# A long-convolution stage: the order of transposes, normalisation and convolution units

## The chip, the cores and the metric

The kernel runs on one core of a Trainium2 chip. The metric is the device time of one execution in microseconds (us), as the median of several runs. Before the change it is 1728.33 us, the median of 3 runs from 1726.06 to 1730.02 us.

## The reference

The reference is a two-layer decoder on x of 16 x 128 x 256 (batch, time, model width). The change lies in one part of its second layer, the long convolution. Its keys and values are both the context `ctx_2048`, its query is the normalised x, and a head is 8 rows wide:

```python
kv = jnp.einsum('bhil,bhjl->bijhl', k_, v_)
kv_f = jnp.fft.rfft(kv, n=fft_size)
kernel_f = jnp.fft.rfft(ssm_kernel, n=fft_size)
y = jnp.fft.irfft(kv_f * kernel_f, n=fft_size)[..., :L]
out = y + kv * D[None, None, None, :, None]
out = jnp.einsum('bijhl,bhil->bjhl', out, q_)
...
x = x + _L1_xattn_ref(ctx_2048, ctx_2048, _layernorm(x, axis=-1), L1_xattn_ssm_kernel, L1_xattn_D, 8)
```

For each of 16 heads, every pair (i, j) of the head's 8 rows is multiplied, convolved in time with the head's filter, and weighed with row i of the query; the sum over i is row j of the output. Since k and v are the same, only 36 of the 64 pairs are computed.

## The kernel before, in words

The kernel is a sequence of stages with a barrier of all engines between them. `stage_long_conv` takes the output `YT` of the stage before it (a state-space scan), adds it to `X`, normalises `X`, computes the convolution and leaves its result in `YT` for the next stage, `norm5`, which begins with transposes of `YT`. The context `CT` and the filters (`toeplitz`, one 128 x 256 matrix a head) are in SBUF already; the stage issues no DMA. The batch of 16 is worked in 4 quarters of 4 rows.

Every engine has its own program, in an order written out by hand, and runs it in that order; semaphores tie them together. The steps are:

- `turn_back(h)`, h = 0 to 7, on TensorE: four transposes of `YT` into one of two banks. `update(h)` on VectorE adds them to `X` and takes statistics; `aggregate(g)` ends the statistics of quarter g. `turn_back(h)` waits until the add of `update(h-2)` is done.
- `normalise(g)` on ScalarE (L1704): eleven small and medium activations that make `xn`, the normalised quarter g, in all 4 batch rows.
- `pair_up(q)` on GpSimd (L1622, 14 products) and `square(q)` on ScalarE (L1735, 2 squares): the 36 products of quarter q in `kv`. Before the change, as after it, GpSimd makes quarters 0, 1 and 2 first, then weighs steps 0 and 1, then makes quarter 3.
- `convolve(unit)` on TensorE (L1678), 64 units, one for each quarter and head: three matmuls in the program, six in the trace, into one of 4 banks. It waits for the quarter's products and for `keep(unit - 4)`.
- `keep(unit)` on ScalarE (L1721): copies the bank back into `kv`.
- `turn_query(k)` on TensorE (L1667) and `keep_query(k)` on ScalarE (L1728), k = 0 to 7, a quarter and a half of the width each: four transposes of `xn`, copied to `XT`.
- Step k of the weighing, k = 0 to 7 (quarter k // 2, half k % 2): VectorE multiplies the main diagonal of the pairs and those above it with the query (8 products, L1643), GpSimd those below it (7 products, L1643); then VectorE sums all 64 (one reduce, L1785). Both wait until all 16 units of the quarter are kept and `keep_query(k)` is done; the reduce of step k waits for GpSimd's step k, and GpSimd's step k for the reduce of step k - 2.

Before the change, TensorE runs `turn_back` 0 to 5, `convolve(0)`, `turn_back(6)`, `convolve(1)`, `turn_back(7)`, `convolve(2)`, and then `in_order`, with `turn_query` 0 to 3 after units 4, 6, 8 and 10. ScalarE runs `square(0)`, `normalise(0)`, `square(1)`, `normalise(1)`, `square(2)`, `square(3)`, `keep(0)`, `normalise(2)`, `keep(1)`, `normalise(3)`, `keep(2)`, and then `in_order`. In quarters 2 and 3 the `turn_query` steps follow the units of heads 8 and 13.

Of the kernel before, what the change touches and what calls it, by code (L numbers as in the profile page):

```python
# [20 lines left out]
CH = D // P  # L21
NG = 4
# [7 lines left out]
def wait(eng, sem, value):  # L30

    if not (isinstance(value, int) and value <= 0):
        eng.wait_ge(sem, value)
# [1556 lines left out]
def stage_long_conv(nc, toeplitz, XT, X, CT, YT, ident, eps):  # L1590

    HD = 8
    HEADS = T // HD
    PAIRS = HD * (HD + 1) // 2
    QB = GB
    QUARTERS = NB // QB
    STEPS = CH * QUARTERS
    UNITS = QUARTERS * HEADS
    HALVES = NB // 2
    TABLES = "natural_log_exp_and_others"  # L1600
    at = [d * HD - d * (d - 1) // 2 for d in range(HD)]
    with ExitStack() as ctx:
# [32 lines left out]
        def query_bank(k):  # L1635

            return turn_bank[(k + 2) % 4]
# [5 lines left out]
            return eng.tensor_tensor(diagonal, kv_rows[c][:, rows, at[d]:at[d] + HD - d],  # L1643
                                     x[:, :, query:HD - d + query], ALU.mult)

        def in_order(convolve, query):

            for quarter in range(QUARTERS):
                first = {4: 0, 6: 1, 8: 2, 10: 3} if quarter == 0 else {8: 2 * quarter, 13: 2 * quarter + 1}
                for h in range(3 if quarter == 0 else 0, HEADS):  # L1650
                    convolve(quarter * HEADS + h)
                    if h in first and (quarter == 0 or quarter > 1):
                        query(first[h])

        with nc.Block() as block:

            @block.tensor
            def _(pe):
                def turn_back(h):
                    wait(pe, added, h - 1)  # L1660
                    for i in range(2):
                        for c in range(CH):
                            last = nc.tensor.transpose(turn_bank[h % 2][:, i * D + c * P:i * D + (c + 1) * P],
                                                       YT[:, c, 2 * h + i, :], ident[:, :])
                    last.then_inc(y_turned, 1)

                def turn_query(k):  # L1667
                    c, quarter = k % CH, k // CH
                    pe.wait_ge(normed, GB * (quarter + 1))
                    pe.wait_ge(added, HALVES)  # L1670
                    wait(pe, query_old, k - 3)
                    wait(pe, q_kept, k - 3)
                    for b in range(QB):
                        last = nc.tensor.transpose(query_bank(k)[:, b * T:(b + 1) * T],
                                                   xn[:, QB * quarter + b, c * P:(c + 1) * P], ident[:, :])
                    last.then_inc(q_turned, 1)

                def convolve(unit):  # L1678
                    quarter, h = unit // HEADS, unit % HEADS
                    pe.wait_ge(paired[quarter], 1)  # L1680
                    pe.wait_ge(squared, CH * (quarter + 1))
                    wait(pe, kept, unit - 3)
                    here = slice(QB * quarter, QB * quarter + QB)
                    out = bank[unit % 4]
                    low_half, high_half = kv[:, 0, here, h, :], kv[:, 1, here, h, :]
                    nc.tensor.matmul(out[:, 0, :], toeplitz[:, h, 0:P], low_half, start=True, stop=True)
                    nc.tensor.matmul(out[:, 1, :], toeplitz[:, h, P:D], low_half, start=True, stop=False)
                    nc.tensor.matmul(out[:, 1, :], toeplitz[:, h, 0:P], high_half, start=False,
                                     stop=True).then_inc(made, 1)

                for h in range(6):
                    turn_back(h)
                convolve(0)
                turn_back(6)
                convolve(1)
                turn_back(7)
                convolve(2)
                in_order(convolve, turn_query)

            @block.scalar  # L1700
            def _(act):
                nc.scalar.preload_act_table_set(TABLES)

                def normalise(g):  # L1704
                    part = slice(GB * g, GB * g + GB)
                    act.wait_ge(aggregated, GB * (g + 1))
                    nc.scalar.activation(lg[:, part], mv[:, part, 1], ACT.Ln, bias=eps[:, :]).then_inc(logged, 1)
                    act.wait_ge(logged, g + 1)
                    nc.scalar.activation(sd[:, part], lg[:, part], ACT.Exp, scale=-0.5).then_inc(rooted, 1)
                    nc.scalar.activation(away[:, part], mv[:, part, 0], ACT.Copy, scale=-1.0).then_inc(rooted, 1)  # L1710
                    act.wait_ge(rooted, 2 * (g + 1))
                    for t in range(GB * g, GB * g + GB):
                        nc.scalar.activation(low[:, t:t + 1], away[:, t:t + 1], ACT.Identity,
                                             scale=sd[:, t:t + 1]).then_inc(lowered, 1)
                    act.wait_ge(lowered, GB * (g + 1))
                    for b in range(GB):
                        t = GB * g + b
                        nc.scalar.activation(xn[:, t, :], X[:, t, :], ACT.Identity, bias=low[:, t:t + 1],
                                             scale=sd[:, t:t + 1]).then_inc(normed, 1)

                def keep(unit):  # L1721
                    quarter, h = unit // HEADS, unit % HEADS
                    act.wait_ge(made, unit + 1)
                    nc.scalar.activation(kv[:, :, QB * quarter:QB * quarter + QB, h, :],
                                         bank[unit % 4][:, :, :].rearrange("p c (b n) -> p c b n", b=QB),
                                         ACT.Copy).then_inc(kept, 1)

                def keep_query(k):  # L1728
                    c, quarter = k % CH, k // CH
                    act.wait_ge(q_turned, k + 1)  # L1730
                    nc.scalar.activation(XT[:, c, QB * quarter:QB * quarter + QB, :],
                                         query_bank(k)[:, :].rearrange("p (b t) -> p b t", b=QB),
                                         ACT.Copy).then_inc(q_kept, 1)

                def square(quarter):  # L1735
                    rows = slice(quarter * QB * HEADS, (quarter + 1) * QB * HEADS)
                    for c in range(CH):
                        nc.scalar.activation(kv_rows[c][:, rows, 0:HD], ct_rows[c][:, rows, :],
                                             ACT.Square).then_inc(squared, 1)

                square(0)
                normalise(0)
                square(1)
                normalise(1)
                square(2)
                square(3)
                keep(0)
                normalise(2)
                keep(1)
                normalise(3)  # L1750
                keep(2)
                in_order(keep, keep_query)

            @block.vector
            def _(dve):
# [19 lines left out]
                for k in range(STEPS):  # L1775
                    c, rows, units = step_of(k)
                    dve.wait_ge(kept, units)
                    dve.wait_ge(q_kept, k + 1)
                    x = query_bank(k)[:, :].rearrange("p (r i) -> p r i", i=HD)
                    for d in range(HD):  # L1780
                        last = weigh(nc.vector, k, c, rows, d, 0, x)
                    last.then_inc(query_old, 1)
                    dve.wait_ge(query_old, k + 1)
                    dve.wait_ge(query_new, k + 1)
                    nc.vector.tensor_reduce(yt_rows[c][:, rows, :], weighed[:, k % 2, :, :, :], AX.X,  # L1785
                                            ALU.add).then_inc(summed, 1)

            @block.gpsimd
            def _(pool):
                for quarter in range(QUARTERS - 1):  # L1790
                    pair_up(nc.gpsimd, quarter)
                for k in range(STEPS):
                    if k == CH:
                        pair_up(nc.gpsimd, QUARTERS - 1)
                    c, rows, units = step_of(k)
                    pool.wait_ge(kept, units)
                    pool.wait_ge(q_kept, k + 1)
                    wait(pool, summed, k - 1)
                    for d in range(1, HD):
                        last = weigh(nc.gpsimd, k, c, rows, d, d, xt_rows[c][:, rows, :])  # L1800
                    last.then_inc(query_new, 1)

# [562 lines left out]
```

## Time and profile before

| | us |
|---|---|
| median of 3 runs | 1728.33 |
| lowest and highest run | 1726.06, 1730.02 |
| profiled execution, its own time | 1726.62 |
| its span | 1724.8 |
| long-convolution stage in it, first matmul to end of the last reduce | 1120.27 to 1227.21 |

In the rows below, a start is in us from the beginning of the span. A line of the timeline can hold several instructions of one kind in a row (x14); its second number is then the time from the start of the first to the end of the last. The brackets give the idle time of the engine just ahead and what ended it.

### The profile page before, as it was taken

To read this page: it belongs to the slowest core of one execution; us is meant where nothing else is said; L and a number is where in the kernel's file an instruction comes from. 1 tells how busy PE (TensorE), PEld (TensorE's weight loads), DVE (VectorE), ACT (ScalarE), POOL (GpSimd) and SP (SyncE) were. 2 spreads that over 40 slices of the span, in tenths; PEclk is the share of its full clock that TensorE was granted. 3 is DMA by queue.
4 is the path that set the end of the run, shared out by engine and by line. 5 is a ranking of instruction groups with operands and counts; after the bars stand their busy time and mean duration, and the time that the engine had idled before them with its cause. 6 is when DMAs were issued, how large, how long until landed. Compare 5 with 4: busy or idle time off the path is not lost. (4 is left out here: it accounts for less than half of the span.)

```text
span 1724.8 us, 21359 instructions
## 1 busy us (share of the span) xinstructions
PE 1389.6 (81%) x6808; PEld 1054.6 (61%) x6808; DVE 992.1 (58%) x1472; ACT 765.9 (44%) x1680; POOL 674.0 (39%) x608
## 2 busy tenths in 40 slices
PE   3899999999998455405668888776289999999997
PEld 3788888888887222104322333276267888888886
DVE  5344444444443687887479999749944333333333
ACT  3344343444443566786455555473143332333221
POOL 2323332332310231270266776488324343434332
PEclk8999999999998686858789999988589999999999
DMA  6320022020000200000100000000110101010001
GB/s 191 78 50 27 24 50 41 8 49 0 0 0 0 89 0 1 0 0 0 63 1 1 0 1 0 1 1 1 50 51 1 51 0 50 1 50 0 0 0 49
DMA packets 36296, 42.17 MB, mean 24 GB/s; under 512 B 4880, under 2 KB 32448, under 8 KB 35968
## 3 DMA queue, kind: packets, MB, share of 16 engines
q1 hardware_dynamic: 36224, 41.30, 8.6%
q8 instruction: 34, 0.56, 0.1%
q14 instruction: 38, 0.31, 0.1%
HBM read 39.19 MB, written 2.10 MB: 24 GB/s over the span
## 5 line engine op out<-in xcount | busy, mean ns | idle before, releaser
L2119 POOL TENSOR_TENSOR moe_hidden_rest<-moe_hidden,moe_hidden_head 128x512 fp32r<-128x512 f32 x100 | 129.8, 1298 | 278.9 <-ACT moe_hidden_head L2060 278.9
L357 POOL TENSOR_TENSOR attn_probs<-attn_probs,attn_inverse_sums 128x512 f32<-128x512 f32 x64 | 66.7, 1042 | 352.7 <-DVE attn_inverse_sums L511 352.7
L2233 DVE TENSOR_TENSOR moe_scaled<-moe_silu,moe_value_bank 128x512 f32<-128x512 f32 x88 | 60.6, 688 | 237.5 <-PE moe_value_bank L1959 234.7
L2084 ACT ACTIVATE moe_silu<-moe_gate_bank 128x512 f32<-128x512 f32 x100 | 59.8, 598 | 303.1 <-PE moe_gate_bank L1959 303.1
L1542 POOL TENSOR_TENSOR s_u<-s_dx,s_b_rows 128x1024 f32<-128x1024 f32 x64 | 150.7, 2356 | 67.5 <-ACT s_b_rows L1506 67.5
L1577 DVE TENSOR_TENSOR_SCAN s_h<-s_decay,s_u 128x1024 f32<-128x1024 f32 x64 | 146.1, 2283 | 7.5 <-ACT s_decay L1520 7.5
L1464 PE MATMUL s_y_bank<-s_hc,all_ident 128*128 128x512 f32 x256 | 128.8, 626 | 2.5 <-ACT s_y L1496 1.5
L555 ACT ACTIVATE attn_probs<-attn_s_bank,attn_neg_max 128x128 f32<-128x128 f32 x256 | 90.7, 366 | 66.9 <-DVE attn_neg_max L504 66.9
L528 ACT ACTIVATE attn_probs_turned<-attn_t_bank 128x512 f32<-128x512 f32 x64 | 38.2, 597 | 164.3 <-PE attn_t_bank L395 164.3
L497 DVE TENSOR_SCALAR attn_keys<-attn_k_bank,attn_bk 128x512 f32<-128x512 f32 x64 | 48.0, 751 | 73.5 <-PE attn_k_bank L376 73.5
L418 PE MATMUL attn_v_bank<-attn_weight_head,attn_xh 128*128 128x256 f32 x256 | 78.3, 306 | 5.9 <-PEq L69 5.9
L1520 ACT ACTIVATE s_decay<-s_delta,s_a 128x508 f32<-128x508 f32 x128 | 82.4, 680 | 1.2 <-DVE s_h L1577 1.2
L504 DVE TENSOR_REDUCE attn_neg_max<-attn_s_bank 128x4 f32<-128x512 f32 x64 | 44.3, 692 | 65.8 <-PE attn_s_bank L441 64.2
L1584 DVE TENSOR_TENSOR s_hc<-s_h,s_c_bank 128x1024 f32<-128x1024 f32 x64 | 78.2, 1221 | 5.5 <-DVE s_h L1577 3.5
L1957 PE MATMUL moe_gate_bank<-moe_xh,moe_weight_head 128*128 128x512 f32 x200 | 79.5, 397 | 1.6 <-issue 1.6
L1957 PE MATMUL moe_y_bank<-moe_hidden_head,moe_weight_head 128*128 128x512 f32 x200 | 79.0, 395 | 1.3 <-POOL moe_hidden_rest L2119 0.8
L1958 PE MATMUL moe_gate_bank<-moe_xh,moe_weight_rest 128*128 128x512 f32 x200 | 79.4, 397 | 0.0
L1959 PE MATMUL moe_y_bank<-moe_hidden_rest,moe_weight_head 128*128 128x512 f32 x200 | 78.8, 394 | 0.0
L1958 PE MATMUL moe_y_bank<-moe_hidden_head,moe_weight_rest 128*128 128x512 f32 x200 | 78.8, 394 | 0.0
L1959 PE MATMUL moe_gate_bank<-moe_xl,moe_weight_head 128*128 128x512 f32 x200 | 78.3, 392 | 0.0
L1957 PE MATMUL moe_value_bank<-moe_xh,moe_weight_head 128*128 128x512 f32 x200 | 78.3, 392 | 0.0
L1959 PE MATMUL moe_value_bank<-moe_xl,moe_weight_head 128*128 128x512 f32 x200 | 78.3, 391 | 0.0
(346 smaller groups left out, 3968.2 us busy)
## 6 DMA issues: line engine op xcount, KB each, us to landing
moe_raw<-in_moe_gate SPq DMA_DIRECT2D x5, 640.0 KB, 4.1
moe_raw<-in_moe_value SPq DMA_DIRECT2D x5, 640.0 KB, 5.2
moe_raw<-in_moe_down SPq DMA_DIRECT2D x5, 640.0 KB, 7.1
all_x<-in_x SPq DMA_DIRECT2D x4, 512.0 KB, 5.6
all_y<-in_ctx SPq DMA_DIRECT2D x1, 2048.0 KB, 12.5
attn_codes<-in_L_attn_wq_codes SPq DMA_DIRECT2D x8, 256.0 KB, 2.5
attn_scales<-in_L_attn_wq_scales SPq DMA_DIRECT2D x32, 64.0 KB, 3.4
attn_codes<-in_L_attn_wk_codes SPq DMA_DIRECT2D x8, 256.0 KB, 3.8
```

Of the source, the lines that this page charges most:

```text
L357: nc.gpsimd.tensor_tensor(PR[:, j, :, :], PR[:, j, :, :], RS[:, j, :].unsqueeze(2).to_broadcast([P, GB, T]), ALU.mult).then_inc(probs_made, 1)
L418: nc.tensor.matmul(v_bank[:, k * PW:(k + 1) * PW], XH[:, c, b, :], WH[:, w, 4 + c, :], start=c == 0, stop=False)
L555: last = nc.scalar.activation(PR[:, j, b, :], s_bank[:, b * T:(b + 1) * T], ACT.Exp, bias=NM[:, j, b:b + 1], accum_out=SM[:, j, b:b + 1])
L1464: last = nc.tensor.matmul(y_bank[:, c, :], ident[:, :], hc[:, n % 2, c, :], start=n == 0, stop=n == STATES - 1)
L1520: last = nc.scalar.activation(decay[k % 2][:, c, :].rearrange("p (b t) -> p b t", b=GB)[:, :, 1:T], delta[:, c, GB * g:GB * g + GB, 1:T], ...
L1542: nc.gpsimd.tensor_tensor(u[:, n % RING, :, :].rearrange("p c (b t) -> p c b t", b=GB), dx[:, :, GB * g:GB * g + GB, :], b_rows[:, k % (2 ...
L1577: nc.vector.tensor_tensor_scan(h[:, n % 2, :, :].rearrange("p c t -> p (c t)"), decay[k % 2][:, :, :].rearrange("p c t -> p (c t)"), u[:, ...
L1584: nc.vector.tensor_tensor(hc[:, n % 2, :, :], h[:, n % 2, :, :], c_bank[:, :].unsqueeze(1).to_broadcast([P, CH, GT]), ALU.mult).then_inc(w ...
L1957: nc.tensor.matmul(out, a_head, b_head, start=first, stop=False)
L1958: nc.tensor.matmul(out, a_rest, b_head, start=False, stop=False)
L1959: return nc.tensor.matmul(out, a_head, b_rest, start=False, stop=last)
L2119: nc.gpsimd.tensor_tensor(HL[:, r, :], hidden[:, r, :], HH[:, r, :].bitcast(F32), ALU.subtract).then_inc(hl_made, 1)
```

## The change

TensorE's order becomes: all eight `turn_back`, `turn_query(0)` and `turn_query(1)`, then the units in order; `turn_query(2)` and `turn_query(3)` follow unit 15. In quarters 2 and 3 nothing moves. The first two `turn_query` no longer wait for all eight adds (they write other banks than `turn_back` does).

ScalarE's order becomes: `square(0)`, `normalise(0)`, `square(1)`, `keep_query(0)`, `keep_query(1)`, then the keeps in order; `normalise(1)`, `(2)` and `(3)` follow the keep of head 7 in quarters 0, 1 and 2; `keep_query(2)` and `(3)` follow unit 15; `square(2)` and `square(3)` follow the last unit of quarters 0 and 1.

The range of diagonals on VectorE and GpSimd is now written with a function `shares`.

```diff
-        def in_order(convolve, query):
-
-            for quarter in range(QUARTERS):
-                first = {4: 0, 6: 1, 8: 2, 10: 3} if quarter == 0 else {8: 2 * quarter, 13: 2 * quarter + 1}
-                for h in range(3 if quarter == 0 else 0, HEADS):
-                    convolve(quarter * HEADS + h)
-                    if h in first and (quarter == 0 or quarter > 1):
-                        query(first[h])
+        def shares(k):
+
+            return 0, 1
...
-                    pe.wait_ge(added, HALVES)
+                    wait(pe, added, HALVES if k >= 2 else 0)
...
-                for h in range(6):
+                for h in range(HALVES):
                     turn_back(h)
-                convolve(0)
-                turn_back(6)
-                convolve(1)
-                turn_back(7)
-                convolve(2)
-                in_order(convolve, turn_query)
+                turn_query(0)
+                turn_query(1)
+                for unit in range(UNITS):
+                    quarter, h = unit // HEADS, unit % HEADS
+                    convolve(unit)
+                    if quarter == 0 and h == HEADS - 1:
+                        turn_query(2)
+                        turn_query(3)
+                    if quarter > 1 and h in (8, 13):
+                        turn_query(CH * quarter + (8, 13).index(h))
...
                 square(0)
                 normalise(0)
                 square(1)
-                normalise(1)
-                square(2)
-                square(3)
-                keep(0)
-                normalise(2)
-                keep(1)
-                normalise(3)
-                keep(2)
-                in_order(keep, keep_query)
+                keep_query(0)
+                keep_query(1)
+                for unit in range(UNITS):
+                    quarter, h = unit // HEADS, unit % HEADS
+                    keep(unit)
+                    if quarter < NG - 1 and h == HEADS // 2 - 1:
+                        normalise(quarter + 1)
+                    if quarter == 0 and h == HEADS - 1:
+                        keep_query(2)
+                        keep_query(3)
+                    if quarter < QUARTERS - 2 and h == HEADS - 1:
+                        square(quarter + 2)
+                    if quarter > 1 and h in (8, 13):
+                        keep_query(CH * quarter + (8, 13).index(h))
...
-                    for d in range(HD):
+                    for d in range(shares(k)[0], HD):
...
-                    for d in range(1, HD):
+                    for d in range(shares(k)[1], HD):
```

## Rows read from the trace of the kernel before

**Rows 1.** Waits in the stage, longest first: who waited for whom, us, times, longest.

```profile
DVE conv_weighed L1643 <- ACT conv_kv L1724: 18.4, 1, 18.4
...
POOL conv_weighed L1643 <- ACT conv_kv L1724: 7.2, 1, 7.2
...
DVE all_y L1785 <- POOL conv_weighed L1643: 3.0, 2, 2.0
```

**Rows 2.** Timeline of VectorE in the stage: start, us, operation.

```profile
1128.90 0.67 DVE L1759 TENSOR_TENSOR all_x<-all_x,conv_turn_bank 128x512 f32<-128x512 f32 x1
...
1154.64 4.41 DVE L1643 TENSOR_TENSOR conv_weighed<-conv_kv,conv_turn_bank 128x512 f32<-128x512 f32 x8 [18.38 <-ACT conv_kv L1724]
1160.04 4.42 DVE L1785 TENSOR_REDUCE all_y<-conv_weighed 128x512 f32<-128x4096 f32 x1 [0.99 <-POOL conv_weighed L1643]
...
1179.53 4.42 DVE L1785 TENSOR_REDUCE all_y<-conv_weighed 128x512 f32<-128x4096 f32 x1 [1.99 <-POOL conv_weighed L1643]
...
1209.91 4.26 DVE L1643 TENSOR_TENSOR conv_weighed<-conv_kv,conv_turn_bank 128x512 f32<-128x512 f32 x8
...
1222.79 4.42 DVE L1785 TENSOR_REDUCE all_y<-conv_weighed 128x512 f32<-128x4096 f32 x1
```

**Rows 3.** Timeline of GpSimd in the stage.

```profile
1120.26 27.22 POOL L1626 TENSOR_TENSOR conv_kv<-context 128x448 f32<-128x448 f32 x42 [17.99 <-POOLq L69]
1154.68 10.44 POOL L1643 TENSOR_TENSOR conv_weighed<-conv_kv,conv_xt 128x448 f32<-128x448 f32 x14 [7.21 <-ACT conv_kv L1724]
...
1174.16 15.65 POOL L1643 TENSOR_TENSOR conv_weighed<-conv_kv,conv_xt 128x448 f32<-128x448 f32 x21
```

**Rows 4.** Timeline of ScalarE in the stage.

```profile
1128.04 1.13 ACT L1738 ACTIVATE conv_kv<-context 128x512 f32<-128x512 f32 x2
...
1134.68 0.39 ACT L1724 ACTIVATE conv_kv<-conv_bank 128x288 f32<-128x288 f32 x1
...
1138.48 0.39 ACT L1724 ACTIVATE conv_kv<-conv_bank 128x288 f32<-128x288 f32 x1
...
1154.19 0.41 ACT L1724 ACTIVATE conv_kv<-conv_bank 128x288 f32<-128x288 f32 x1 [0.32 <-PE conv_bank L1688]
...
1165.95 0.41 ACT L1724 ACTIVATE conv_kv<-conv_bank 128x288 f32<-128x288 f32 x1 [0.32 <-PE conv_bank L1688]
```

**Rows 5.** Timeline of TensorE in the stage.

```profile
1129.42 0.85 PE L1686 MATMUL conv_bank<-conv_kv,conv_toeplitz 128*128 128x144 f32 x2 [2.28 <-POOL conv_kv L1626]
...
1139.01 0.48 PE L1686 MATMUL conv_bank<-conv_kv,conv_toeplitz 128*128 128x144 f32 x2 [2.05 <-ACT conv_kv L1724]
...
1142.82 0.82 PE L1686 MATMUL conv_bank<-conv_kv,conv_toeplitz 128*128 128x144 f32 x2 [2.83 <-ACT conv_kv L1724]
...
1144.39 1.06 PE L1674 MATMUL conv_turn_bank<-all_ident,conv_xn 128*128 128x128 f32 x4
1145.24 0.69 PE L1686 MATMUL conv_bank<-conv_kv,conv_toeplitz 128*128 128x144 f32 x2
...
1146.69 0.69 PE L1686 MATMUL conv_bank<-conv_kv,conv_toeplitz 128*128 128x144 f32 x2
```

**Rows 6.** Stretches: length, busy us (instructions) by engine, granted clock, DMA share, GB/s.

```profile
1122.00:1124.00 2.00, 1.74 (x9) 1.34 (x8) 1.97 (x5) 0.68 (x2) 2.00 (x4) 0.52 0.00 0
1124.00:1126.00 2.00, 0.90 (x7) 0.42 (x5) 1.93 (x9) 1.42 (x7) 2.00 (x4) 1.00 0.00 0
...
1129.40:1134.10 4.70, 4.68 (x20) 4.67 (x21) 2.74 (x10) 4.63 (x13) 4.70 (x8) 0.50 0.00 2
1134.10:1137.00 2.90, 2.87 (x24) 2.63 (x22) 1.82 (x7) 2.80 (x11) 2.90 (x5) 0.99 0.00 0
1137.00:1142.80 5.80, 0.97 (x6) 0.80 (x7) 0.00 (x0) 5.70 (x18) 5.80 (x10) 0.84 0.00 0
1142.80:1147.60 4.80, 4.78 (x20) 4.79 (x21) 0.00 (x0) 2.67 (x7) 4.67 (x8) 0.50 0.02 5
1147.60:1154.70 7.10, 7.10 (x60) 7.10 (x59) 0.06 (x1) 4.48 (x10) 0.02 (x1) 0.99 0.00 0
```

## The prediction, made before the changed kernel ran

> **What bounds the kernel now.** I read the list of waits of the stage first, since the change touches this stage alone. The longest wait between working engines is VectorE's, 18.4 us for the keeps of ScalarE, and GpSimd waits 7.2 us for the same thing [rows 1]. Then VectorE's timeline. The reader is to see two parts: up to 1154.64 VectorE idles, and from there it is a chain of eight weighings of about 4.3 us, each with a reduce of 4.42 us behind it, that ends the stage at 1222.79 + 4.42 = 1227.21 [rows 2]. In this chain it waits twice for GpSimd, 0.99 and 1.99 us; after the second, at 1179.53, it has no wait left. So the end is set by when that reduce, of step 2, can start. It is released by GpSimd, whose own timeline is: 42 pair products from 1120.26 to 1147.48, 7.2 us of idle, and from 1154.68 a row of work without a gap (steps 0 and 1 in 10.44 us, the products of quarter 3 until 1174.16, then step 2) [rows 3]. A step on GpSimd is 10.44 / 2 = 5.22 us, so step 2 ends at 1179.38, which is when the reduce starts. Therefore the chain is: keep of unit 15, GpSimd's first step at 1154.68, 24.85 us of GpSimd, VectorE to the end. The stage's end lies 1227.21 - 1154.68 = 72.53 us behind GpSimd's first step.
>
> Why is unit 15 late? ScalarE's timeline shows the keep of unit 0 at 1134.68 and that of unit 1 only 3.80 us later, with a normalisation between [rows 4]; unit 0 itself ran at 1129.42 [rows 5]. TensorE has four banks and stalls for those keeps, 2.05 us ahead of 1139.01 and 2.83 us ahead of 1142.82 [rows 5]. The table of stretches shows the second price: TensorE's granted clock is at its lower level (0.50, 1.2 GHz) from 1129.4 to 1134.1 and again, after those pauses, from 1142.8 to 1147.6 [rows 6]. A unit takes 1146.69 - 1145.24 = 1.45 us there [rows 5]; at the higher level (2.4 GHz) 16 units take 1165.95 - 1154.19 = 11.76 us, 0.735 us each [rows 4].
>
> **The start of the new order.** `turn_back(7)` needs the add of `update(5)`, which ends at 1128.90 + 0.67 = 1129.57 [rows 2]; with 0.06 us of hand-over (an estimate) it starts at 1129.63. Behind it stand two `turn_query`; their `xn` is ready, since ScalarE had done `normalise(0)` before its second pair of squares at 1128.04 [rows 4]. Four transposes at the lower clock take 1145.24 - 1144.39 = 0.85 us [rows 5], so the first unit starts at 1129.63 + 3 x 0.85 = 1132.18. That is 2.76 us later than before, and the products of quarter 0 (14 of 42, done when the first unit ran at 1129.42 [rows 3, 5]) are ready, so no wait is added.
>
> **The clock.** Twice in the rows the lower level ended after 4.7 to 4.8 us of unbroken TensorE work [rows 6]. In the new order the unbroken work begins with `turn_back(7)`, so I let the clock rise at 1129.63 + 4.70 = 1134.33. Until then 2.15 / 1.45 = 1.48 units are done.
>
> **Sixteen units.** Unit 7 ends at 1134.33 + 6.52 x 0.735 = 1139.12 and its keep starts there. `normalise(1)` now lies behind it: the next keep starts 3.80 us after it, at 1142.92. TensorE runs four units on, to 1134.33 + 10.52 x 0.735 = 1142.06, and then waits for the keep of unit 8; from the start of such a keep to the next unit it took 1139.01 - 1138.48 = 0.53 us [rows 4, 5]. So units 12 to 15 start at 1143.45, a stall of 1.4 us, and end at 1146.39; a keep is 0.41 us [rows 4]; quarter 0 is kept at 1146.8 in place of 1154.60.
>
> **What is late next.** GpSimd is still at its 42 products until 1147.48 [rows 3]. It becomes the limit, 0.7 us behind the keeps: its first step starts at 1147.48, 1154.68 - 1147.48 = 7.20 us earlier. VectorE, with its own first step at 1146.8 to 1151.2, waits for GpSimd's to 1152.7, as it waited 0.99 us before; for step 2 both orders wait for the same GpSimd row, and so the whole tail moves by 7.20 us. The 3.0 us of such waits [rows 1] stay.
>
> **What is moved and costs nothing by this count.** Each has its cover. `turn_query(2)` and `(3)`, now behind unit 15, hold unit 16 up by 2 x 0.44 us (half of 0.85, an estimate for the higher clock); their copies are wanted by step 2, 18.5 us later. `square(2)` and `(3)`, 1.13 us each [rows 4], are wanted 12 us or more after their new places. `normalise(2)` and `(3)` cost a stall of 1.4 us in quarters 1 and 2. Quarter 1 is then kept at 1146.4 + 0.9 + 11.76 + 1.4 + 0.5 = 1161.0, and VectorE's step 2 wants it at 1165.9: 4.9 us of cover. Quarter 3 needs products that GpSimd ends at 1167.0; 16 units and two transposes of a query more give about 1181, with `turn_query(7)` waiting for VectorE's step 3 1183.5, and step 6 wants them at 1202.7: 19 us of cover. If a cover were gone, what is over it would be added one for one. The `shares` edit gives the same two ranges as before (all 8 diagonals for VectorE, 7 for GpSimd): nothing. The dropped wait of the first two `turn_query` for all adds is needed by the order and adds no time. The stage issues no DMA, and no queue of SyncE is passed.
>
> **Sum.** -7.20 us on the profiled execution, 1726.62 to 1719.42. That execution lies 1.71 us under the median; the runs are compared by medians, so the forecast is 1728.33 - 7.20 = 1721.1.
>
> **Bounds of what the trace doesn't show.** It shows no stretch in which the transposes lead straight into the units. Best end: the clock is high all through; unit 15 is kept at about 1144.6, and GpSimd still binds, so the gain stays 7.20. Worst end: the clock is low for all 16 units; 1132.18 + 16 x 1.45 + 0.45 = 1155.8, 1.2 us later than before. I take the rise at 4.70 us, as both rows of it agree. The second unknown is the new pause of 1.4 us: a pause of 2.05 us left the unit behind it at the higher clock (0.48 us for two matmuls, against 0.69 at the lower [rows 5]), but two pauses with one unit between them ended at the lower one [rows 6]. One pause of 1.4 us is nearer to the first.
>
> **Rivals.**
> (a) *The clock binds in place of GpSimd.* If it falls at the pause, units 12 to 15 take 4 x 1.45 in place of 4 x 0.735, 2.86 us more: kept at 1149.7, a gain of 4.9 us, 1723.4. For it speaks the average of 0.84 between 1137.0 and 1142.8 [rows 6], against it the row at 1139.01.
> (b) *The clock starts to climb only with the units.* Then it rises at 1132.18 + 4.70 = 1136.88; 3.24 units are done by then, unit 7 ends at 1140.38, units 12 to 15 start at 1144.71, and quarter 0 is kept at 1148.1: a gain of 6.6 us, 1721.7; with the fall of (a) 1151.0, 3.7 us, 1724.6. Against it: from 1122 to 1124 TensorE ran transposes alone at 0.52, and from 1124 to 1126 it had 1.00 [rows 6], before the first unit. So transposes did raise the clock here.
> The Trainium skill (TensorE: Matmul & The Clock Gate, Part 4: PE-mode transpose) says that transpose mode doesn't bring the full clock on, as it doesn't count as busy work in the same way. By that rule the time would be that of (b); the row of 1124 to 1126 differs from it, so I give it little.
> (c) *The first quarter stays cold, or something else gates the first step:* no gain, 1728 to 1729.5. For it speaks that 9.5 us of the stage ran at 0.50; against it, that unbroken work ended both of these stretches.
> (d) *Slower: the pauses that the normalisations make in each of the first three quarters keep the clock low through all 64 units.* At 64 x 1.45 + 6 x 0.85 = 97.9 us the last unit is kept near 1230.6 (0.5 us for the keep), two steps of VectorE (2 x 8.68) follow, to 1248: 20.7 us later, 1749. It decides once the last unit comes after 1209.91, when step 6 started before [rows 2], a mean of (1209.91 - 1132.18 - 5.1) / 64 = 1.13 us a unit. Against it: 7 us behind 1147.6 at 0.99 [rows 6], and only one pause a quarter.
> (e) *The change doesn't do what it says:* for VectorE's diagonal that is so, as worked out; the forecast doesn't use it.
>
> **How the numbers follow.** Forecast with GpSimd as the limit: 0.60; (a): 0.16; (b): 0.07; (c): 0.13; (d): 0.04; (e) is in all of them. A measurement of this kernel can tell a change of about 0.2% from none, 3.5 us, that is under 1724.9. Forecast, (a) and (b) are faster, (c) the same, (d) slower: 0.83, 0.13, 0.04. The range goes from the lowest run with the whole gain, 1726.06 - 7.20 = 1718.9, to the highest with the smallest gain of (a) and (b) together, 1730.02 - 3.7 = 1726.3.
>
> **What would show it.** In the changed profile: first unit near 1132.2; keep of unit 15 near 1146.8; GpSimd's timeline with no gap between the 42 products and its first step; VectorE's first reduce released by GpSimd near 1152.7 and that of step 2 near 1172.3; stage end near 1220.0; and one granted-clock rise near 1134.3 with none lost at the pause near 1142. It is wrong if a gap stays in GpSimd's row at 1147.5, if the stretches show 0.50 behind 1142, or if steps 4 to 7 wait for ScalarE.

## The result, and the profile after

The changed kernel takes 1722.09 us (median of 6 runs, 1720.93 to 1723.83), the kernel before 1730.14 us beside it (median of 6, 1726.06 to 1731.86; the three earlier runs are among these six). The ratio is 0.9956, with a 95% interval from 0.9943 to 0.9970: 0.44% faster, some 7.6 us.

In the profiled execution of the changed kernel the stage begins at 1122.70 us, 2.44 us later than in that of before, through work ahead of the stage that the change doesn't touch. So the two are best compared from the start of GpSimd's first product. GpSimd's timeline, which answers to [rows 3]:

```profile
1122.70 27.22 POOL L1626 TENSOR_TENSOR conv_kv<-context 128x448 f32<-128x448 f32 x42 [18.00 <-POOLq L69]
1149.88 10.42 POOL L1643 TENSOR_TENSOR conv_weighed<-conv_kv,conv_xt 128x448 f32<-128x448 f32 x14
1160.25 9.14 POOL L1626 TENSOR_TENSOR conv_kv<-context 128x448 f32<-128x448 f32 x14
1169.32 15.62 POOL L1643 TENSOR_TENSOR conv_weighed<-conv_kv,conv_xt 128x448 f32<-128x448 f32 x21
```

The idle time of 7.21 us ahead of the first step is gone: GpSimd goes from its 42 products straight into step 0, 27.18 us after its start in place of 34.42. Each piece of work takes what it took before. VectorE's timeline, which answers to [rows 2]:

```profile
1149.32 4.42 DVE L1643 TENSOR_TENSOR conv_weighed<-conv_kv,conv_turn_bank 128x512 f32<-128x512 f32 x8 [12.77 <-ACT conv_kv L1723]
1155.24 4.42 DVE L1789 TENSOR_REDUCE all_y<-conv_weighed 128x512 f32<-128x4096 f32 x1 [1.50 <-POOL conv_weighed L1643]
...
1174.68 4.42 DVE L1789 TENSOR_REDUCE all_y<-conv_weighed 128x512 f32<-128x4096 f32 x1 [1.95 <-POOL conv_weighed L1643]
...
1217.98 4.42 DVE L1789 TENSOR_REDUCE all_y<-conv_weighed 128x512 f32<-128x4096 f32 x1
```

The two waits for GpSimd are still there (1.50 and 1.95 us, 0.99 and 1.99 before), and behind the second there is none. The stage ends at 1222.40, 99.70 us after GpSimd's start; before it was 1227.21 - 1120.26 = 106.95 us. That is 7.25 us, inside the interval of the result (0.30% to 0.57%, some 5.2 to 9.9 us). ScalarE's and TensorE's timelines show what stands in place of [rows 4] and [rows 5]:

```profile
1136.15 0.41 ACT L1723 ACTIVATE conv_kv<-conv_bank 128x288 f32<-128x288 f32 x1 [0.44 <-PE conv_bank L1683]
...
1141.30 0.41 ACT L1723 ACTIVATE conv_kv<-conv_bank 128x288 f32<-128x288 f32 x1 [0.33 <-PE conv_bank L1683]
...
1145.13 1.27 ACT L1723 ACTIVATE conv_kv<-conv_bank 128x288 f32<-128x288 f32 x4
...
1148.87 0.41 ACT L1723 ACTIVATE conv_kv<-conv_bank 128x288 f32<-128x288 f32 x1 [0.33 <-PE conv_bank L1683]
```

```profile
1133.17 1.92 PE L1669 MATMUL conv_turn_bank<-all_ident,conv_xn 128*128 128x128 f32 x8
1134.88 0.69 PE L1681 MATMUL conv_bank<-conv_kv,conv_toeplitz 128*128 128x144 f32 x2
...
1145.66 0.48 PE L1681 MATMUL conv_bank<-conv_kv,conv_toeplitz 128*128 128x144 f32 x2 [1.46 <-ACT conv_kv L1723]
```

The first keep comes 13.45 us after GpSimd's start (14.42 before), but the second follows it 0.74 us later, not 3.80. There is one pause of TensorE in the quarter, 1.46 us behind `normalise(1)`, and unit 15 is kept 26.58 us after the start in place of 34.34. The stretches, which answer to [rows 6]:

```profile
1124.00:1125.00 1.00, 1.00 (x6) 0.67 (x5) 0.97 (x3) 1.00 (x2) 1.00 (x2) 0.50 0.00 0
...
1134.00:1135.00 1.00, 1.00 (x7) 1.00 (x6) 0.99 (x3) 0.60 (x1) 1.00 (x3) 0.50 0.00 0
1135.00:1136.00 1.00, 1.00 (x8) 1.00 (x8) 0.97 (x3) 0.60 (x1) 1.00 (x3) 0.72 0.00 0
1136.00:1137.00 1.00, 1.00 (x10) 1.00 (x10) 0.52 (x5) 0.52 (x2) 1.00 (x2) 1.00 0.03 8
...
1144.00:1145.00 1.00, 0.20 (x2) 0.00 (x0) 0.00 (x0) 1.00 (x3) 1.00 (x3) 1.00 0.00 0
1145.00:1146.00 1.00, 0.34 (x3) 0.37 (x4) 0.00 (x0) 1.00 (x5) 1.00 (x3) 1.00 0.00 0
```

The granted clock rises once, near 1135.6, and keeps its higher level through the pause at 1144.

### The profile page after: what moved, and what is told of

Its sections match the earlier page's. It is cut to its first block and busy times, and to the rows that moved or that the text cites. A ratio compares the mean times of both kernels' runs of the same rounds, so it can differ in the third digit from the quotient of the medians.

```text
span 1719.9 us, 21356 instructions
## 1 busy us (share of the span) xinstructions
PE 1390.1 (81%) x6807; PEld 1051.5 (61%) x6808; DVE 995.2 (58%) x1472; ACT 763.9 (44%) x1680; POOL 672.9 (39%) x608
## 5 line engine op out<-in xcount | busy, mean ns | idle before, releaser
L1962 PE MATMUL moe_value_bank<-moe_xh,moe_weight_rest 128*128 128x512 f32 x200 | 78.3, 391 | 0.0
```

Of the source, the lines that this page charges most:

```text
L1962: nc.tensor.matmul(out, a_rest, b_head, start=False, stop=False)
```

## The experiments

The theory, called A in the expectations: the gain comes from ScalarE, whose normalisations and squares no longer stand ahead of and between the first keeps, and it is cut off at 7.2 us by GpSimd's 42 products. The rival, B: it comes from TensorE, whose start is now unbroken. "After the start" below means after GpSimd's first product of the stage, in the profile of each kernel. All kernels are the changed one with the edit shown; each ratio is against the kernel before, run beside it.

| kernel | ratio, 95% interval | unit 15 kept | GpSimd's first step | stage end |
|---|---|---|---|---|
| before | 1 | 34.34 | 34.42 | 106.95 |
| changed | 0.9956, 0.9943 to 0.9970 | 26.58 | 27.18 | 99.70 |
| scalar_order_back | 0.9996, 0.9985 to 1.0007 | 34.71 | 34.79 | 107.23 |
| tensor_order_back | 0.9955, 0.9941 to 0.9970 | 26.81 | 27.17 | 99.72 |
| all_products_first | 0.9996, 0.9986 to 1.0006 | 26.99 | 36.21 | 106.67 |
| last_products_late | 0.9936, 0.9920 to 0.9952 | 26.50 | 27.16 | 97.68 |
| adds_waited_for | 0.9974, 0.9959 to 0.9989 | 29.35 | 29.43 | 101.95 |
| diagonal_to_gpsimd | 0.9942, 0.9924 to 0.9960 | 26.72 | 27.20 | 96.06 |
| shared_products | 0.9999, 0.9985 to 1.0012 | 26.65 | 27.67 | 105.91 |
| late_and_diagonal | 0.9950, 0.9932 to 0.9967 | 26.70 | 27.20 | 94.73 |
| products_one_at_a_time | 0.9933, 0.9916 to 0.9950 | 26.74 | 26.82 | 94.74 |

The last three columns are us after the start, worked out from the timelines of ScalarE, GpSimd and VectorE as above, from one profiled execution of each kernel.

**scalar_order_back.** ScalarE's normalisations and squares go back to their old places, all together; which of them matters most was not tried. The copies of the queries stay where TensorE's new order wants them.

```diff
+                normalise(1)
+                square(2)
+                square(3)
                 keep_query(0)
                 keep_query(1)
...
                     keep(unit)
-                    if quarter < NG - 1 and h == HEADS // 2 - 1:
-                        normalise(quarter + 1)
+                    if unit < 2:
+                        normalise(unit + 2)
...
-                    if quarter < QUARTERS - 2 and h == HEADS - 1:
-                        square(quarter + 2)
```

> ScalarE's normalisations and squares go back ahead of and between the first keeps, as before the change; TensorE keeps the new order. Theory A (the gain comes from taking the normalisations out of the way of the first keeps): keep of unit 0 about 15.9 us after the first products of GpSimd start, then pauses of TensorE of about 3 us after units 4 and 5, the clock back at its lower level behind them, unit 15 kept near 34.3 us in place of 26.6; the whole gain is lost, ratio to before about 1.000 (0.998 to 1.002), some 7 us over the changed kernel. Theory B (the gain comes from doing the back transposes and the first queries first, so that TensorE's work is unbroken): most of the gain stays, ratio 0.996 to 0.998.

The ratio is 0.9996: the whole gain is gone, with TensorE's new order in place. TensorE's and GpSimd's timelines of this kernel:

```profile
1139.63 0.48 PE L1681 MATMUL conv_bank<-conv_kv,conv_toeplitz 128*128 128x144 f32 x2 [0.57 <-ACT conv_kv L1723]
...
1143.43 0.82 PE L1681 MATMUL conv_bank<-conv_kv,conv_toeplitz 128*128 128x144 f32 x2 [2.83 <-ACT conv_kv L1723]
...
1147.24 0.82 PE L1681 MATMUL conv_bank<-conv_kv,conv_toeplitz 128*128 128x144 f32 x2 [2.03 <-ACT conv_kv L1723]
```

```profile
1158.31 10.41 POOL L1643 TENSOR_TENSOR conv_weighed<-conv_kv,conv_xt 128x448 f32<-128x448 f32 x14 [7.60 <-ACT conv_kv L1723]
```

TensorE stalls for 0.57, 2.83 and 2.03 us, as it did before for 2.05 and 2.83; behind the last two the first two matmuls of a unit take 0.82 us (the lower clock; 0.48 behind the first), and GpSimd's gap of 7.60 us is back. Unit 15 is kept 8.13 us later than in the changed kernel: 3.97 us of that are the stalls (5.43 us in sum against 1.46), and most of the rest goes with the lower clock, as some five units at 1.45 us in place of 0.735 make 3.6 us (an estimate). Theory A stands, B falls.

**tensor_order_back.** TensorE's start is put back, while ScalarE's normalisations and squares keep their new places. Queries 0 and 1 follow units 4 and 6 again, and their copies on ScalarE with them (not in the lines below); queries 2 and 3 stay behind unit 15, and the dropped wait stays dropped.

```diff
-                for h in range(HALVES):
+                for h in range(6):
                     turn_back(h)
-                turn_query(0)
-                turn_query(1)
...
                     convolve(unit)
+                    if unit < 2:
+                        turn_back(6 + unit)
+                    if unit in (4, 6):
+                        turn_query((4, 6).index(unit))
```

> TensorE's start goes back to the order of before (unit 0 after six back transposes, the last two behind units 0 and 1, queries 0 and 1 behind units 4 and 6); ScalarE's normalisations stay put off. Theory A: the first unit starts 9.2 us after the products begin in place of 12.2, on the lower clock; unit 15 is kept near 26.9 us in place of 26.6, still ahead of the end of the 42 products at 27.2, so the time is that of the changed kernel, ratio to before 0.995 to 0.997. Theory B: unit 15 is kept several us later than 27.2 and the ratio is 0.998 to 1.000.

GpSimd's timeline of this kernel:

```profile
1121.23 27.23 POOL L1626 TENSOR_TENSOR conv_kv<-context 128x448 f32<-128x448 f32 x42 [18.00 <-POOLq L69]
1148.40 10.44 POOL L1643 TENSOR_TENSOR conv_weighed<-conv_kv,conv_xt 128x448 f32<-128x448 f32 x14
```

The ratio is 0.9955 and the stage is 99.72 us long, that of the changed kernel. Its first unit starts at 1130.38 - 1121.23 = 9.15 us after the start in place of 12.18, on the lower clock, and unit 15 is kept 26.81 us after it all the same. So doing all back transposes first is worth nothing by itself; it is only one of two orders that suit ScalarE's new one.

**all_products_first.** GpSimd makes all four quarters' products ahead of its first step.

```diff
-                for quarter in range(QUARTERS - 1):
+                for quarter in range(QUARTERS):
                     pair_up(nc.gpsimd, quarter)
...
-                    if k == CH:
-                        pair_up(nc.gpsimd, QUARTERS - 1)
```

> GpSimd makes the products of quarter 3 ahead of its first step too, 9.1 us more in front and 9.1 us less behind step 1. Theory A (GpSimd's 42 products set the start of the first step): the first step starts at 36.3 us in place of 27.2, the first reduce waits 9 us longer; the wait of 1.95 us ahead of the reduce of step 2 goes, so the tail moves by 9.0 - 1.95 = 7.0 us: about 1729, ratio to before 0.999 to 1.001. Rival (the keep of unit 15 sets it, or VectorE's own step): no change, ratio 0.9956.

GpSimd's and VectorE's timelines of this kernel:

```profile
1121.61 36.30 POOL L1626 TENSOR_TENSOR conv_kv<-context 128x448 f32<-128x448 f32 x56 [18.00 <-POOLq L69]
1157.82 15.60 POOL L1643 TENSOR_TENSOR conv_weighed<-conv_kv,conv_xt 128x448 f32<-128x448 f32 x21
```

```profile
1163.18 4.42 DVE L1789 TENSOR_REDUCE all_y<-conv_weighed 128x512 f32<-128x4096 f32 x1 [10.13 <-POOL conv_weighed L1643]
```

The first step starts 9.03 us later than in the changed kernel, the wait of 1.95 us goes, and the stage is 6.97 us longer, where 7.0 was expected; the ratio is 0.9996. Unit 15 is kept as early as ever, so GpSimd's products are what sets the start.

**last_products_late.** The other way round: the products of quarter 3 behind step 3.

```diff
-                    if k == CH:
+                    if k == 2 * CH:
                         pair_up(nc.gpsimd, QUARTERS - 1)
```

> GpSimd makes the products of quarter 3 behind its step 3 in place of step 1. Theory A: step 2 of GpSimd starts at the keep of unit 31, near 40.9 us, and ends near 46 us, so the reduce of step 2 no longer waits 1.95 us; the products of quarter 3 end near 60.5 us, 20 us ahead of step 6, and TensorE's last units lie further back but still ahead of it. 1.9 us under the changed kernel, ratio to before 0.9945. Rival (quarter 3 becomes late): steps 6 and 7 of VectorE wait for ScalarE, no gain or a loss.

The stage is 2.02 us shorter, and no reduce behind the first waits for GpSimd. The ratio is 0.9936; its interval overlaps with that of the changed kernel, so it is the stage length that speaks here, not the time. TensorE's last units come later, and GpSimd now waits 4.80 us for them in step 6, which no reduce waits for.

**adds_waited_for.** Queries 0 and 1 wait for all adds, as before.

```diff
-                    wait(pe, added, HALVES if k >= 2 else 0)
+                    wait(pe, added, HALVES)
```

> The changed kernel with one wait put back: queries 0 and 1 wait for all eight adds again. Theory A: the eighth add ends 12.65 us after the products begin, so unit 0 starts at 14.4 us in place of 12.2; unit 15 is kept at 28.8 us, or up to 31 us if the 2 us pause of TensorE delays its clock; the slack of 0.6 us to the end of the 42 products is used up and the rest is added: 1.6 to 3.8 us over the changed kernel, ratio to before 0.9965 to 0.998. Rival (the start of the units has cover): no change, ratio 0.9956.

GpSimd's timeline of this kernel:

```profile
1152.79 10.43 POOL L1643 TENSOR_TENSOR conv_weighed<-conv_kv,conv_xt 128x448 f32<-128x448 f32 x14 [2.22 <-ACT conv_kv L1723]
```

Unit 15 is kept 2.77 us later, GpSimd's step 0 then waits 2.22 us for it, and the stage is 2.25 us longer; the difference, 0.5 us, is about the slack that the keeps had (0.6 us). So with ScalarE out of the way the start of the units has next to no cover: the chain changes hands within a microsecond.

**diagonal_to_gpsimd.** The function `shares` gives the main diagonal of steps 4 to 7 to GpSimd.

```diff
-            return 0, 1
+            return (1, 0) if k >= 4 else (0, 1)
```

> From step 4 on, GpSimd takes the main diagonal in place of VectorE (the edit that the function of the shares allows). Theory A (VectorE's weighing and reduce are the whole chain behind step 2): each of four steps loses 1.09 us on VectorE, while GpSimd's 5.2 us become about 6.4, under the 7.6 of VectorE: 4.3 us under the changed kernel, ratio to before 0.993. Rival (GpSimd, which starts each of these steps only behind a reduce of VectorE, becomes the bound): VectorE waits for it ahead of the reduces, no gain.

VectorE's weighing falls from about 4.27 to 3.34 us and GpSimd's step grows from 5.21 to 6.43 us; GpSimd still idles ahead of each (1.3 to 1.9 us). The stage is 3.64 us shorter, a little under the 4.3 expected, as a step lost some 0.93 us and not the 1.09 us of the diagonal.

**shared_products.** VectorE, idle for 12.8 us ahead of its first step, makes the products of quarter 2.

```diff
-            return 0, 1
+            return (1, 0) if k >= 1 else (0, 1)
...
                     aggregate(g)
+                pair_up(nc.vector, 2)
...
-                for quarter in range(QUARTERS - 1):
+                for quarter in (0, 1, 3):
                     pair_up(nc.gpsimd, quarter)
...
-                    if k == CH:
-                        pair_up(nc.gpsimd, QUARTERS - 1)
```

> VectorE, idle for 12.8 us ahead of its first step, makes the products of quarter 2 there (about 8.7 us, from 13.8 to 22.5 us after the products begin); GpSimd makes those of quarters 0, 1 and 3 ahead of its first step and none later; GpSimd takes the main diagonal from step 1 on. Theory A: the first step of GpSimd still starts at 27.2 us, step 2 at the keep of unit 31 near 41 us, the wait of 1.95 us ahead of the reduce of step 2 goes and seven steps of VectorE lose 1.09 us each: stage end 90.9 us after the products begin in place of 99.7, 8.8 us under the changed kernel, 1713, ratio to before 0.9905. Rival (two engines that make products at the same time slow each other, or the last quarters' units come late): the 42 products of GpSimd take longer than 27.2 us, or VectorE waits for ScalarE in steps 4 to 7, and the gain is under 5 us.

This missed by 15 us: the stage is 105.91 us long in place of 90.9. VectorE's groups of instructions by line and shape (busy us, mean ns behind the bar), the first line from the stretch 1139 to 1147, the next two from 1154 to 1160, the last two from 1160 to 1169:

```profile
L1626 DVE TENSOR_TENSOR conv_kv<-context 128x448 f32<-128x448 f32 x1 | 13.7, 13654 | 0.0
...
L1626 DVE TENSOR_TENSOR conv_kv<-context 128x320 f32<-128x320 f32 x1 | 6.7, 6714 | 0.0
L1626 DVE TENSOR_TENSOR conv_kv<-context 128x384 f32<-128x384 f32 x1 | 5.2, 5208 | 0.0
...
L1626 DVE TENSOR_TENSOR conv_kv<-context 128x448 f32<-128x448 f32 x1 | 0.6, 610 | 0.0
L1626 DVE TENSOR_TENSOR conv_kv<-context 128x384 f32<-128x384 f32 x1 | 0.6, 597 | 0.0
```

And the two engines' timelines:

```profile
1125.91 27.71 POOL L1626 TENSOR_TENSOR conv_kv<-context 128x448 f32<-128x448 f32 x42 [18.00 <-POOLq L69]
1153.58 12.45 POOL L1643 TENSOR_TENSOR conv_weighed<-conv_kv,conv_xt 128x448 f32<-128x448 f32 x15
1177.85 6.46 POOL L1643 TENSOR_TENSOR conv_weighed<-conv_kv,conv_xt 128x512 f32<-128x512 f32 x8 [11.82 <-DVE all_y L1790]
```

```profile
1139.68 29.36 DVE L1626 TENSOR_TENSOR conv_kv<-context 128x448 f32<-128x448 f32 x14
1168.96 4.26 DVE L1643 TENSOR_TENSOR conv_weighed<-conv_kv,conv_turn_bank 128x512 f32<-128x512 f32 x8
```

One product of 128 x 448 took VectorE 13.65 us while GpSimd worked, and the same shape 0.61 us once GpSimd waited (from 1166). Three products took 25.6 us beside GpSimd, the eleven behind them 3.8 us in sum. GpSimd lost 0.5 us in 27.2. The expectation had taken VectorE's rate from weighings, whose one operand is in PSUM and which run beside GpSimd almost without loss (4.26 to 4.42 us against 4.22 in the changed kernel); these products have both operands in SBUF. The Trainium skill (GPSIMD Engine Reference, 8. Key points) says that GpSimd shares its SBUF interfaces with VectorE and that VectorE instructions with two SBUF inputs contend for them. The trace agrees, and shows that in this contention VectorE loses nearly everything.

**late_and_diagonal** and **products_one_at_a_time.** The first joins the two edits that gained (the first block). The second has these two and adds the second block, as a test of that reading: GpSimd makes two quarters only ahead of its first step, so that it idles while VectorE makes the products of quarter 2.

```diff
-            return 0, 1
+            return (1, 0) if k >= 4 else (0, 1)
...
-                    if k == CH:
+                    if k == 2 * CH:
                         pair_up(nc.gpsimd, QUARTERS - 1)
```

```diff
                     aggregate(g)
+                pair_up(nc.vector, 2)
...
-                for quarter in range(QUARTERS - 1):
+                for quarter in range(2):
                     pair_up(nc.gpsimd, quarter)
```

> The two edits that gained, together: the products of quarter 3 behind GpSimd's step 3, and the main diagonal to GpSimd from step 4 on. If they add up (GpSimd has the room in both places): the stage ends near 94.5 us after the products begin, against 99.7 in the changed kernel, 97.7 and 96.1 with one of them; ratio to before 0.9915 to 0.993. Rival (GpSimd, now with the products and the longer steps behind one another, becomes the bound in steps 4 to 7): VectorE waits for it by more than 1 us in sum, and the end is no better than 96.

> As the kernel with both edits, but VectorE makes the products of quarter 2 and GpSimd makes only quarters 0 and 1 ahead of its first step (until 18.2 us after the start), so that GpSimd idles while VectorE works. Theory C (VectorE's products of two SBUF operands are held up while GpSimd works): VectorE's first product ends only near 18.5 us, the others take 0.3 to 0.6 us each and end near 25 us, ahead of the keep of unit 15; stage end near 94.3 us. Rival (such a product is slow on VectorE whatever GpSimd does, 29.4 us for fourteen): they end near 43 us, VectorE's first step starts 16 us late, stage end near 110 us.

In the second kernel VectorE's fourteen products take 9.19 us in place of 29.36, and end at 1147.84, 3.8 us ahead of its first step. GpSimd's row and VectorE's:

```profile
1124.89 18.16 POOL L1626 TENSOR_TENSOR conv_kv<-context 128x448 f32<-128x448 f32 x28 [18.00 <-POOLq L69]
```

```profile
1138.65 9.19 DVE L1626 TENSOR_TENSOR conv_kv<-context 128x448 f32<-128x448 f32 x14
1151.66 4.43 DVE L1643 TENSOR_TENSOR conv_weighed<-conv_kv,conv_turn_bank 128x512 f32<-128x512 f32 x8 [3.82 <-ACT conv_kv L1723]
```

GpSimd's row of 28 products ends at 1143.05, and 4.8 us later VectorE is done: it is the sharing, not the product, that costs. Both stages are 94.7 us long, 5.0 us under the changed kernel, as the two single gains (2.02 and 3.64) nearly add up; the missing 0.7 us is a new wait of VectorE for GpSimd ahead of the reduce of step 4 (0.71 us in the first kernel, 1.09 in the second). The times follow this less well: 0.9933 for the second, but 0.9950 for the first, which was expected under 0.993. In its profile the stage starts late, 4.5 us behind that of the changed kernel. In ScalarE's line of the scan stage ahead (duration and start of the table load), first the changed kernel, then late_and_diagonal:

```profile
L1520 ACT ACT_TABLE_LOAD  x1: 1283/1283/1283, 883.0 to 883.0; - x1
```

```profile
L1520 ACT ACT_TABLE_LOAD  x1: 1283/1283/1283, 887.4 to 887.4; - x1
```

So 4.4 us went ahead of anything that differs between the two. Such a spread of some microseconds lies over every kernel here (the kernel before ran from 1725.06 to 1732.72 us beside these two); the experiments leave open what makes it. By the stage's length both beat the changed kernel; by the runs, the intervals still overlap with its own.

## Why the prediction came out as it did

The forecast was 1721.1 us, and 1722.09 was measured, beside a kernel before that took 1730.14 us and not 1728.33. The stage became 7.25 us shorter (7.20 forecast), and the ratio times the kernel before gives 7.6 us. The mechanism was right; the clock, a step on the way, was not. By the steps:

- *What bounds the kernel.* Right, and shown from both sides: ScalarE's order undone brings 34.71 us and the whole loss; more products in front move the end by 6.97 us.
- *The start of the new order.* The first unit was put at 1132.18 - 1120.26 = 11.92 us after the start and came at 12.18. `turn_back(7)` came 0.19 us late: the first twelve transposes took 2.98 us at the lower clock, 2.80 in the kernel before, whose clock fell only after the stage had begun (0.74 from 1120 to 1121).
- *The clock.* This step missed. The rise was put 4.70 us behind `turn_back(7)`, 14.07 us after the start; it came near 1135.6 - 1122.70 = 12.9 us, 3.3 us behind `turn_back(7)`. The 4.7 us on which two rows agreed did not hold from one kernel to the next: tensor_order_back has its rise about 3.6 us behind the first unit.
- *The sixteen units.* Unit 15 was kept at 26.58 us where 26.5 was forecast, and that is luck: three misses offset each other. The first unit came 0.26 us late; the earlier rise more than made up for it, so that unit 7 was kept 0.26 us early; and units 12 to 15 took 3.21 us from the first start to the last keep (1145.66 to 1148.87), not 4 x 0.735 = 2.94, as the keep of unit 12 started 1.01 us behind its unit, where 0.735 was counted. A miss of up to 0.6 us here would not have shown in the time at all, as GpSimd's products ended that much later.
- *The pause.* 1.4 us was forecast, 1.46 measured, and the clock stayed up; rival (a) didn't occur, in this profile or in the other eight with the same pause of 1.46 us.
- *What is late next.* GpSimd's 42 products, with 0.6 us over the keeps (0.7 forecast); the first step at 27.18 us (27.22 forecast). Both waits of VectorE stayed.
- *Covers.* The moved queries and squares cost nothing: no wait of steps 2 to 7 is for ScalarE.
- *Rivals (b) to (e).* (b) had the rise 4.70 us behind the first unit; it came 0.7 us behind it. (c) and (d) would need a gap in GpSimd's row at 1149.9 or a clock of 0.50 behind the pause; neither is there. (e) holds for `shares`: the same two ranges, and the same 8 and 7 products in each step.

In the kernel before, the clock rose in the stage behind transposes alone [rows 6]. It did so too in diagonal_to_gpsimd, whose TensorE has the same work there as the changed kernel's: the clock was 0.50 at the start and 0.99 from 1127 to 1128, 2.9 us later, when no more than twelve transposes had run. In the changed kernel the same transposes, 40 in all, left it at 0.50, and it rose behind the start of the first unit. Of the eleven profiles here four show the first kind and seven the second; what decides between them stays open. The four differ from the rule of the Trainium skill that the prediction weighed (TensorE: Matmul & The Clock Gate, Part 4: PE-mode transpose), and the seven do not.

## What to carry to other kernels

Where an engine's hand-written order puts medium work between short steps of a chain (here normalisations between copies out of four banks), move that work behind the chain's first full round, to where its result is next wanted: the gain is what the chain loses in stalls and in the clock behind them. Before counting it, look for the engine that is free latest behind the chain, as it cuts the gain off; here two edits to that engine and its neighbour shortened the stage by 5.0 us more. And before handing work to an idle engine, take its price from a row with the same kinds of operands in the same memories, beside the same neighbours.

## What was not expected of the hardware

A VectorE product of two SBUF operands took 13.65 us beside a busy GpSimd and 0.61 us beside an idle one, while GpSimd's 42 products were slowed from 27.22 to 27.71 us. GpSimd's products took 0.41 to 0.94 us each, so that VectorE's one lasted over some twenty of them. In the changed kernel VectorE's weighings, with one operand in PSUM, took 4.26 to 4.42 us beside a working GpSimd and 4.22 us in step 7, beside an idle one.
